# Four graph layers on one core: the passage from the second to the third layer rearranged

**Trace summary.** How to read it: one execution, slowest core, us unless ns; L and a number is a source line. 1 busy time by engine, 2 the same in 40 slices (tenths; PEclk the granted TensorE clock), 3 DMA queues, 4 the chain that set the end, 5 groups by cost and what they waited for, 6 DMA issues and landing times.

```text
span 676.1 us, 10623 instructions
## 1 busy us (share of the span) xinstructions
PE 644.3 (95%) x4024; PEld 572.6 (85%) x4024; DVE 562.2 (83%) x1022; ACT 392.4 (58%) x625; POOL 126.3 (19%) x139
## 2 busy tenths in 40 slices
PE   6789999999999999999989899999999999999995
PEld 5689999988899999999977678888888878888894
DVE  2675568789889899999989999889989987867655
ACT  3459543244556565665689889778678426433420
POOL 0120251134023434344327000000100110100000
PEclk9889999999999999999999999999999999999999
DMA  8999703000322313132232223212212163374401
GB/s 302 378 402 355 235 24 148 1 1 0 100 90 66 122 63 126 63 125 91 98 128 68 94 95 122 95 63 95 81 65 72 67 216 115 114 260 167 145 1 62
DMA packets 37649, 83.12 MB, mean 123 GB/s; under 512 B 3168, under 2 KB 9952, under 8 KB 34528
## 3 DMA queue, kind: packets, MB, share of 16 engines
q1 hardware_dynamic: 37600, 82.46, 34.9%
HBM read 80.35 MB, written 2.10 MB: 122 GB/s over the span
## 4 chain that ended last, share of the span: by engine, by line
PE 72%; DVE 16%; issue 4%; DMA 3%; ACT 3%; SPq 1%; POOL 0%; DVEq 0%; POOLq 0%; ACTq 0%
PE PS L160 18%; PE PS L492 12%; PE PS L828 11%; PE PS L1597 9%; PE PS L799 7%; PE PS L174 6%; PE PS L816 3%; DMA ring<-adjT 2%; PE PS L1611 2%; DVE Zacc L1743 1%; DVE TT L534 1%; PE PS L803 1%; PE PS L450 1%; DVE WL L1010 1%; DVE EL L1681 1%
## 5 line engine op out<-in xcount | busy, mean ns | idle before, releaser
L201 POOL TENSOR_TENSOR rstd<-rstd,mhalf 128x4 f32<-128x4 f32 (+1 forms) x13 | 17.3, 1327 | 333.6 <-DVE rstd L196 333.6
L828 PE MATMUL PS<-UH,WH 128*128 128x256 f32 x256 | 75.6, 295 | 1.6 <-DVE WL L1010 1.5
L898 ACT ACTIVATE WH<-PS 128x512 fp32r<-128x512 f32 x64 | 37.9, 594 | 66.9 <-PE PS L816 66.9
L492 PE MATMUL PS<-UH,MH 128*128 128x256 f32 x256 | 72.8, 284 | 1.1 <-DVE UL L559 1.1
L492 PE MATMUL PS<-UH,AL 128*128 128x256 f32 x256 | 72.4, 283 | 0.0
L492 PE MATMUL PS<-UL,MH 128*128 128x256 f32 x256 | 72.4, 283 | 0.0
L828 PE MATMUL PS<-UH,WL 128*128 128x256 f32 x256 | 72.4, 283 | 0.0
L828 PE MATMUL PS<-UL,WH 128*128 128x256 f32 x256 | 72.3, 282 | 0.0
L1363 ACT ACTIVATE MH<-ring 128x1024 fp32r<-128x1024 f32 x32 | 33.8, 1060 | 50.6 <-PE PS L1597 34.3
L971 POOL TENSOR_TENSOR row_dots<-X,GW 128x256 f32<-128x256 f32 x64 | 51.9, 845 | 50.0 <-DVE X L1044 45.7
L160 PE MATMUL PS<-EH,UH 128*128 128x512 f32 x128 | 52.7, 412 | 3.3 <-DVE EL L1681 3.3
(11 more groups left out here) (196 smaller groups left out, 1943.8 us busy)
## 6 DMA issues: line engine op xcount, KB each, us to landing
ring<-adjT SPq DMA_DIRECT2D x20, 1024.0 KB, 6.1
ring<-adj SPq DMA_DIRECT2D x16, 1024.0 KB, 4.8
ring<-adjT SPq DMA_DIRECT2D x32, 512.0 KB, 3.6
A<-adjT SPq DMA_DIRECT2D x12, 1024.0 KB, 11.0
A<-adj SPq DMA_DIRECT2D x8, 1024.0 KB, 13.2
X<-x SPq DMA_DIRECT2D x4, 512.0 KB, 10.6
out<-X SPq DMA_DIRECT2D x3, 512.0 KB, 3.5
out<-X SPq DMA_DIRECT2D x2, 256.0 KB, 2.1
```

The source lines that it names most:

```text
L201: pool.tensor_tensor(rstd[:, 0:n], rstd[:, 0:n], mhalf[:, 0:n], ALU.pow).then_inc(roots_ready, 1)
L492: last = pe.matmul(PS[:, 2 * c + i // 2, (i % 2) * D:(i % 2) * D + D], m, u[:, t + r, :], start=(t + r == 0 and k == 0 and i % 2 == 0), st ...
L828: last = pe.matmul(PS[:, 6 + t % 2, 0:D], w[:, jt, :], u[:, jt, :], start=(jt == 0 and n == 0), stop=(jt == NT - 1 and n == 2))
L898: act.activation(WH[:, UJ * g:UJ * g + UJ, :].rearrange("p t i -> p (t i)"), PS[:, 4 + g % 2, :], ACT.Copy).then_inc(turned_high, 1)
```

**Timings so far.**

| what | value |
|---|---|
| median of three executions | 676.66 us |
| the profiled execution, its time | 677.91 us |
| its span | 676.1 us |
| PE busy | 644.3 us (95%) |
| DVE busy | 562.2 us (83%) |
| ACT busy | 392.4 us (58%) |
| POOL busy | 126.3 us (19%) |
| chain that ended last | PE 72%, DVE 16%, issue 4%, DMA 3%, ACT 3% |

**Task.**

```python
def _L1_gnn_ref(x, adj, weight, bias, node_w, edge_w):
    node_att = softmax(x @ node_w, axis=0)
    h = x @ edge_w
    e = where(adj > 0, h @ h.T, NEG_BIG)
    edge_att = softmax(e, axis=1)
    support = x @ weight
    return adj * (node_att * edge_att) @ support + bias

def _L2_gnn_ref(x, adj_a, adj_b, W_sa, a_sa, W_gcnb, b_gcnb, Wa, ba, Wb, bb):
    attn_a = sigmoid(concatenate([adj_a @ x, x], axis=1) @ Wa.T + ba)
    attn_b = sigmoid(concatenate([adj_b @ x, x], axis=1) @ Wb.T + bb)
    h = x @ W_sa
    s_left, s_right = h @ a_sa[0, :Hd], h @ a_sa[0, Hd:]
    scores = s_left[:, None] + s_right[None, :]
    e = where(adj_a != 0, exp(-leaky_relu(scores, 0.01)), 0.0)
    attn = e / (sum(e, axis=1, keepdims=True) + 1e-05)
    x_b = adj_b @ (x @ W_gcnb) + b_gcnb
    return sigmoid(attn_a * (attn @ h) + attn_b * x_b)

x = _layernorm(x + _L1_gnn_ref(x, adj, ...))
x = _layernorm(x + _L2_gnn_ref(x, adj, adj, ...))
```

**Modification.** It makes the left scores by multiplying a column of `dots`, broadcast over 128 weight columns, with the identity, one product of 128 columns for each tile, in place of DVE's diagonals and a product with ones. It keeps the first quarter of the support in buffers of its own, SUH and SUL, so that `split_high(0)` waits only for the first four normalised tiles. The four turns of the last tile go to four banks (4, 5, 0, 1) in a row; the first two `left_rows` follow them, and the third comes after two adjacency halves. On ACT, the copies of the first feature quarter and of the first two adjacency halves come ahead of the last tile's high copies, and the sum of dots of tile 12 comes behind them. On DVE the order follows. The sum Zacc of a chunk begins with one add of the first two attention halves, in place of a copy of the first and an add of the second.

```diff
@@ -657,6 +657,8 @@
             WH = sb(lay, "WH", [P, NT, P], F32R)
             WL = sb(lay, "WL", [P, NT, P], F32R)
             row_dots = sb(lay, "row_dots", [P, 4, D])
+            SUH = sb(lay, "SUH", [P, TC, D], F32R)
+            SUL = sb(lay, "SUL", [P, TC, D], F32R)
             logit = sb(lay, "logit", [P, NT])
             natt = sb(lay, "natt", [P, NT])
             small1 = sb(lay, "small1", [P, 8])
@@ -706,6 +708,10 @@
                 r, b = r - NT // 2, b - NT // 2
             return sum(NT - 1 - q for q in range(r)) + b - r - 1
 
+        def turn_bank(t, g):
+
+            return g - 2 if t == NT - 1 and g >= 2 else 4 + g % 2
+
         def keeps(t, c):
 
             return max(t + 1, c * TC) < c * TC + TC
@@ -721,8 +727,9 @@
                 return XTH[:, k, cols], XTL[:, k, cols]
             if kind == "edge":
                 return HH[:, k, cols], HL[:, k, cols]
-            return (UH[:, i:i + 2, :].rearrange("p t d -> p (t d)"),
-                    UL[:, i:i + 2, :].rearrange("p t d -> p (t d)"))
+            h, l = (SUH, SUL) if i < TC else (UH, UL)
+            return (h[:, i:i + 2, :].rearrange("p t d -> p (t d)"),
+                    l[:, i:i + 2, :].rearrange("p t d -> p (t d)"))
 
         def prepare_job(pe, n):
             kind, i, k = jobs[n]
@@ -805,15 +812,16 @@
                 last.then_inc(scored, 1)
 
             def turn(t, g):
+                bank = turn_bank(t, g)
 
                 if g % 2 == 0:
                     pe.wait_ge(weighted, 2 * t + g // 2 + 1)
-                if t * NU + g >= 2:
+                if t * NU + g >= 2 and bank >= NC:
                     pe.wait_ge(turned_high, t * NU + g - 1)
                     pe.wait_ge(turned_low, t * NU + g - 1)
                 for r in range(UJ):
                     jt = UJ * g + r
-                    last = pe.transpose(PS[:, 4 + g % 2, r * P:r * P + P],
+                    last = pe.transpose(PS[:, bank, r * P:r * P + P],
                                         S[:, t % 2, jt * P:jt * P + P], ident[:, :])
                 last.then_inc(turned, 1)
 
@@ -824,7 +832,8 @@
                 pe.wait_ge(turned_low, t * NU + g + 1)
                 for r in range(UJ):
                     jt = UJ * g + r
-                    for n, (w, u) in enumerate(((WH, UH), (WH, UL), (WL, UH))):
+                    sh, sl = (SUH, SUL) if jt < TC else (UH, UL)
+                    for n, (w, u) in enumerate(((WH, sh), (WH, sl), (WL, sh))):
                         last = pe.matmul(PS[:, 6 + t % 2, 0:D], w[:, jt, :], u[:, jt, :],
                                          start=(jt == 0 and n == 0),
                                          stop=(jt == NT - 1 and n == 2))
@@ -866,12 +875,13 @@
             for t in range(2, NT):
                 tile(t)
             pe.wait_ge(masked, NT * NC)
-            left_rows(pe, 0)
             turn(NT - 1, 0)
             turn(NT - 1, 1)
             turn(NT - 1, 2)
+            turn(NT - 1, 3)
+            left_rows(pe, 0)
+            left_rows(pe, 1)
             weigh(NT - 1, 0)
-            turn(NT - 1, 3)
             weigh(NT - 1, 1)
             weigh(NT - 1, 2)
             weigh(NT - 1, 3)
@@ -896,7 +906,7 @@
             def high(t, g):
                 act.wait_ge(turned, t * NU + g + 1)
                 act.activation(WH[:, UJ * g:UJ * g + UJ, :].rearrange("p t i -> p (t i)"),
-                               PS[:, 4 + g % 2, :], ACT.Copy).then_inc(turned_high, 1)
+                               PS[:, turn_bank(t, g), :], ACT.Copy).then_inc(turned_high, 1)
 
             def keep(t, c):
 
@@ -934,16 +944,15 @@
                 high(NT - 2, g)
             exponent(NT - 1, 1)
             high(NT - 2, 3)
-            sum_dots(act, NT - 4)
-            high(NT - 1, 0)
-            high(NT - 1, 1)
+            split_high(act, 0, normed1, high2)
+            high_half(act, 0, 0)
+            high_half(act, 0, 1)
+            for g in range(NU):
+                high(NT - 1, g)
             copy_left(act, 0)
             leak(act, 0, 0)
-            high(NT - 1, 2)
             exponent_half(act, 0, 0)
-            high(NT - 1, 3)
-            high_half(act, 0, 0)
-            high_half(act, 0, 1)
+            sum_dots(act, NT - 4)
 
         @parts.gpsimd
         def _(pool):
@@ -1007,7 +1016,7 @@
             def low(t, s, g):
                 v.wait_ge(turned_high, t * NU + g + 1)
                 w = slice(UJ * g, UJ * g + UJ)
-                v.tensor_tensor(WL[:, w, :].rearrange("p t i -> p (t i)"), PS[:, 4 + g % 2, :],
+                v.tensor_tensor(WL[:, w, :].rearrange("p t i -> p (t i)"), PS[:, turn_bank(t, g), :],
                                 WH[:, w, :].rearrange("p t i -> p (t i)").bitcast(F32),
                                 ALU.subtract).then_inc(turned_low, 1)
 
@@ -1067,8 +1076,6 @@
                     take_rows(t - 2, s)
                 if t < NT - 1:
                     mask_bias(t + 1, 1 - s, (t + 1) // 2)
-                else:
-                    left_diagonals(v, 0)
                 low(t - 1, 1 - s, 3)
                 weight_rows(t, s)
                 row_scale(t, s)
@@ -1114,18 +1121,14 @@
             for t in range(2, NT - 1):
                 tile(t)
             tile(NT - 1)
-            low(NT - 1, 1, 0)
-            low(NT - 1, 1, 1)
+            for g in range(NU):
+                low(NT - 1, 1, g)
+            split_low(v, 0, high2, features2)
+            low_half(v, 0, 0, raw_half(0))
             take_rows(NT - 2, 0)
-            low(NT - 1, 1, 2)
-            left_diagonals(v, 1)
-            low(NT - 1, 1, 3)
+            low_half(v, 0, 1, raw_half(1))
             masked_half(v, 0, 0)
-            low_half(v, 0, 0, raw_half(0))
-            left_diagonals(v, 2)
             normalise_tile(NT - 2, 0)
-            split_low(v, 0, high2, features2)
-            low_half(v, 0, 1, raw_half(1))
             take_rows(NT - 1, 1)
             split_low(v, 1, high2, features2)
             low_half(v, 0, 2, raw_half(2))
@@ -1158,8 +1161,6 @@
             RA = sb(lay, "RA", [P, TC, D])
             gate = sb(lay, "gate", [P, TC, 2])
             zr = sb(lay, "zr", [P, TC])
-        diag = RA[:, :, :].rearrange("p (a b) d -> p a (b d)", a=2)
-
         flat_RE = RE[:, :, :].rearrange("p a b -> p (a b)")
         Wgcn_raw = flat_RE[:, 0:DK * (D + 2)].rearrange("p (k d) -> p k d", k=DK)
         Wsa_raw = flat_RE[:, DK * (D + 2):DK * (2 * D + 2)].rearrange("p (k d) -> p k d", k=DK)
@@ -1180,7 +1181,7 @@
         half_loaded = [sem(f"half_loaded{i}") for i in range(HS)]
         unit3_loaded = [sem(f"unit3_loaded{i}") for i in range(NU)]
         high2, features2, high3, features3 = sem("high_2"), sem("features_2"), sem("high_3"), sem("features_3")
-        diag_made, left_out, left_copied = sem("diag_made"), sem("left_out"), sem("left_copied")
+        left_out, left_copied = sem("left_out"), sem("left_copied")
         half_high, half_low = sem("half_high"), sem("half_low")
         leaked, exps = sem("leaked"), sem("exps")
         att_masked = sem("att_masked")
@@ -1297,7 +1298,7 @@
 
         def split_high(act, q, normed, high):
             act.wait_ge(normed, TC * q + TC)
-            if normed is normed1:
+            if normed is normed1 and q:
                 act.wait_ge(summed, NT)
             t = slice(UJ * q, UJ * q + UJ)
             act.activation(UH[:, t, :], X[:, t, :], ACT.Copy).then_inc(high, 1)
@@ -1381,7 +1382,6 @@
                     act.wait_ge(mix_in, c)
                 act.activation(RE[:, j, :], PS[:, 6 + j % 2, 0:D + 1], ACT.Copy).then_inc(att_rows_read, 1)
 
-            split_high(act, 0, normed1, high2)
             split_high(act, 1, normed1, high2)
             high(0, 2)
             leak(act, 0, 1)
@@ -1483,9 +1483,11 @@
 
         def left_rows(pe, c):
 
-            pe.wait_ge(diag_made, (c + 1) * TC)
-            pe.matmul(PS[:, 2 + c, :], ones[:, :], diag[:, c % 2, :],
-                      start=True, stop=True).then_inc(left_out, 1)
+            pe.wait_ge(dots_taken, 4 * (c + 1) * TC)
+            for j in range(TC):
+                last = pe.matmul(PS[:, 2 + c, j * P:j * P + P], dots[:, c * TC + j, 0:1].to_broadcast([P, P]),
+                                 ident[:, :], start=True, stop=True)
+            last.then_inc(left_out, 1)
 
         @parts.tensor
         def _(pe):
@@ -1540,10 +1542,9 @@
                     adj(c + 1, 0)
                 att(c, 7)
 
-            left_rows(pe, 1)
-            left_rows(pe, 2)
             adj(0, 0)
             adj(0, 1)
+            left_rows(pe, 2)
             adj(0, 2)
             adj(0, 3)
             for h in range(4, NH):
@@ -1655,12 +1656,9 @@
             last.then_inc(half_summed, 1)
             rows3_half(1)
 
-        def left_diagonals(v, c):
-            if c >= 2:
-                v.wait_ge(left_out, c - 1)
-            for j in range(TC):
-                v.tensor_scalar(diag[:, c % 2, j * P:j * P + P], ident[:, :],
```

(26 more changed lines are left out.)

**Effect.** The kernel needs nearly the same time, 0.45% less.

The changed kernel takes 672.79 us (median of 20 executions) beside 676.62 us (20 executions of the kernel before). The ratio is 0.9955, interval 0.9942 to 0.9968, so the gain is 3.05 us (0.0045 x 676.62), between 2.2 and 3.9. The two medians differ by more, 3.83 us, because the times fall into groups about 2 us apart and the two kernels have different shares in them. Of the kernel before, 8 executions took 673.8 to 675.5 us, 9 took 676.3 to 677.6 and 3 took 679.5 to 679.7; of the changed one, 14 took 671.3 to 673.0, 5 took 674.6 to 675.0 and 1 took 677.0. Group against group the medians differ by 2.2 us in the first (674.9 and 672.7) and by 2.1 in the second (676.85 and 674.7).

What follows compares the result with a forecast made beforehand. The prediction took nearly saturated DVE, with PE waiting for it, to bound the passage from 334 to 400 us. Removing 4.7 us and giving back 1.5 left 3.2: 676.7 - 3.2 = 673.5 us, range 671.0 to 676.0.

Steps and rivals of the forecast that it cites:

- PE's waits as the cap, with later chunks worth nothing: 334 to 400 us: PE's waits for DVE, 6.6 us, cap the gain; copies removed in later chunks count nothing.
- 4.7 us of a saturated engine: Passage between layers: DVE loses four groups of left diagonals, 3.5 us, and the first chunk's copy into Zacc, 1.23 us.
- The stall behind GpSimd: DVE's normalising of tile 14 waits for the inverse root behind GpSimd's delayed product of tile 13; 1.5 us given back.
- The rival: Stall grows to full product plus root, and PE pays for loading broadcast columns: 679 us; slower given 0.06.
- The sum: DVE arrives 4.7 - 1.5 = 3.2 us earlier at the next chunk, after which PE runs without a stop.
- The broadcast costs PE nothing to speak of: On PE, broadcast products stream as many columns as the products with ones; counted equal.
- The danger of slow narrow products with broadcast weights: Part of the 679 us case: PE pays extra for loading a broadcast column before each narrow product.

**Why the prediction was right, and where a step missed.**

The prediction was 673.5 us, faster, on this ground: from 334 to 400 us DVE is full and PE waits for it, so work taken from DVE brings the next chunk forward. The time measured is 672.79 us; by the ratio to the kernel before that is 3.05 us less (2.2 to 3.9), where 3.2 were forecast.

**Main cause.** DVE has less to do between the last tile of the second layer and the second chunk of the third: 3.47 us of diagonals and one copy of 1.23 us are gone. In the traces the stretch from the row scale of tile 14 to the second chunk fell from 71.23 to 68.83 us; what follows takes 276.2 and 276.3 us. Of the 2.40 us, the one add alone gave 0.94 (kernel before plus this part), the broadcast products on top of it 0.77, and the own support buffers with the new order 0.69 more, after paying for a new wait. The parts depend on each other. With the diagonals put back into the changed kernel the stretch was 71.07 us and the ratio went from 0.9955 back to 0.9983: without the broadcast, the buffers and the new order lengthen the stretch by 0.78 (71.07 beside 70.29 with the add alone). So in the new order the broadcast carries about 2.2 us. How much of that is the diagonals' own work stays open, since one product of GpSimd took 4.17 us in that trace and delayed ACT's copies.

Executions of one kernel fall into groups about 2 us apart. The medians of the lowest group, each beside the kernel before in its own series, bear the traces out:

| kernel | stretch shorter than before, in the trace | time less than before, lowest groups |
|---|---|---|
| before, with the one add | 0.94 us | 0.9 us |
| before, with the one add and the broadcast products | 1.71 us | 1.6 us |
| the whole change | 2.40 us | 2.2 us |
| the whole change, diagonals back on DVE | 0.16 us | 0.2 us |
| the whole change, GpSimd's root ahead of its product | 3.66 us | 3.5 us |
| the same, with ACT's third feature copy earlier | 3.88 us | 3.9 us |

**PE's waits as the cap, with later chunks worth nothing: held.** The forecast was that PE's 6.6 us of waits for DVE bound the gain. The waits of PE for WL (1.1 us) and for the first UL (0.8 us) are gone, as forecast; of 7.1 us of waits in the stretch (the 6.6 and 0.5 for TAL at its end) 4.9 remain, for EL, ML and TAL. In the three later chunks the copies into Zacc went too and bought nothing, since PE sets the time there.

**"4.7 us of a saturated engine" all off: missed.** This is the step that failed. The forecast counted four groups of diagonals (3.5 us) and a copy (1.2 us) as time that DVE gains in full, and read "saturated" from 390 to 400 us. Three of the four groups stand between 334.9 and 348.3 us, and there the kernel before has DVE busy only 13.13 of 15 us (335 to 350), with waits for ACT. With only the add and the broadcast in the kernel before, 4.7 us less work on DVE shortened the stretch by 1.71 us. DVE's waits for ACT grew in their stead: for WH from 1.2 to 2.8 us, for UH from 0.5 to 1.3 us. Up to a product of PE that stands behind the third group and ahead of the fourth, the stretch took 50.92 us with the broadcast and 50.90 without, and from there on 18.60 and 19.39: the first three groups gave nothing in that order, the fourth 0.8 us. The first group gave nothing in the new order either, as the row scale of tile 15 comes 10.02 us after that of tile 14 with it and without it. Even without the wait for GpSimd's root the whole change would have given 71.23 - 67.57 = 3.66 us, not 4.7.

**The stall behind GpSimd: held in kind, and near in net size.** The forecast was that the sum of dots of tile 12, moved behind ACT's copies, delays GpSimd's product of tile 13 and the root queued behind it, and gives back 1.5 us. The trace shows DVE idle for 2.54 us at just that place. With GpSimd's root placed ahead of its product, and nothing else changed, the stretch fell from 68.83 to 67.57 us: the stall cost 1.26 us, since half of its 2.54 us turned into a wait of 1.2 us for ACT's copy of the features. With that copy moved forward as well the wait went on to the next copy (1.6 us) and the stretch to 67.35 only. So ACT, busy 9.5 to 10 of every 10 us from 350 to 380 in the changed kernel, is what DVE waits for next; that no other order of ACT would end this wait is not shown. The rival, in which the stall grows to the full product and its root while DVE and GpSimd slow each other, came in part: the product took 4.53 us instead of 2.80.

**The sum: near by some luck.** The overestimated removal (4.7 for 3.66) and the overestimated stall (1.5 for 1.26) have opposite signs and left 3.2 us beside 2.40 in the traces. The 3.05 of the times lies nearer, but it also holds the unequal shares of the groups of executions; group against group the change gives 2.2 us. In two other series of the kernel before, 18 of 28 and 11 of 21 executions fell into the lowest group, where it was 8 of 20 beside the 14 of 20 of the changed kernel, so the shares vary with no change to the kernel.

**The broadcast costs PE nothing to speak of: held.** In the chain that ended last the first group of left scores takes 0.86 us as 2 instructions before and 0.91 us as 8 instructions in the changed kernel. The danger of slow narrow products with broadcast weights did not come true. The profile shows these products in pairs of instructions, and 0.86 us for 512 columns at 2.4 GHz is 4 cycles for a column. The Trainium skill ("FP8 and Floating Point Precision", "TensorE Precision Notes") gives four passes through the array for true FP32; the trace agrees with it.

**What to carry to other kernels.**

On an engine that is busy 98% of a stage (DVE here, 49.2 of 50 us from 350 to 400 before), ask of every instruction that you take away what the next one waits for: here 3.47 us of diagonals were worth 0.8 us in an order where copies of another engine bounded what came next. Read the busy share at each place where work goes away, not once for the whole stage: three of the four groups lay where DVE had waits. When an instruction moves back on one engine (a sum on ACT), follow its consumer's queue to the end: the product that waited for it held up an unrelated root on GpSimd, and DVE paid 2.54 us of idling for it. An unrelated short instruction belongs ahead of a long one that may wait.

**What the runs showed of the hardware.**

- GpSimd and DVE slow each other. GpSimd's four products of a tile took 2.80 us beside DVE's low halves WL, which have one input in PSUM, and 4.5 to 6.5 us where DVE ran instructions of 1024 columns with two SBUF inputs (9.21 in one trace); DVE's masked half took 1.76 us beside them instead of 1.22. In one trace a single product took 4.17 us (median 0.74) while three DVE instructions with two SBUF inputs each ran back to back at their full pace of 1.22 us, though the product's record starts first (353.30 and 353.37 us). What decides which of the two is slowed is not shown. The Trainium skill ("SBUF — State Buffer", "Who interferes with whom") says that a DVE instruction with two SBUF inputs contends with a GpSimd instruction that reads SBUF; these rows agree, and show the wait spanning several DVE instructions in a row.
- The start of the program varies by more than the change is worth: the row scale of tile 14 came at 325.5 to 330.1 us in seven traces, at 328.65 and 325.53 in two whose programs are alike up to it. It goes with the granted clock in the first 60 us: one slice of 5 us at a mean of 0.66 in the four traces that reach the row scale at 325.5 to 325.9 us, two at 0.66 or 0.67 in those at 327.8 and 328.65, and several, down to 0.50, in the one at 330.08. In the kernel before, PE had waited 1.95 and 1.90 us for DVE just ahead of its two; the changed kernel has such a wait of 1.89 us at 43.95 us without a lower clock behind it. A comparison of two spans would have given 5.1 us for a change worth 2 to 3.
- In the kernel with the diagonals put back, PE waited 2.33 us, until 377.35 us, and the granted clock, 1.00 ahead of it, was 0.86 in 375 to 380 us and 0.80 in 380 to 385, means of stretches spent partly at 1.2 and partly at 2.4 GHz. The twelve products right behind the wait took 4.43 us in the chain; 24 take 5.70 us at full clock. This cost the kernel nothing that its stretch shows, since DVE, busy 19.60 of the 19.70 us that follow, set its end. In the kernel with GpSimd's root and a feature copy of ACT moved ahead, ten products took 3.88 us instead of 2.33, and PE's next wait for DVE shrank from 1.7 to 0.2 us.
